# Inverse square roots on GpSimd's power operation in a two-block transformer kernel

### What does this kernel compute?

```python
# block 0
x = x + attn(_ln(x) * (scale1 + 1) + shift1) * gamma1      # _ln: (x - m) / sqrt(v + 1e-6)
#   inside attn, for each of 16 heads of 16 channels:
qn = q / maximum(norm(q), 1e-12) * sm
kn = k / maximum(norm(k), 1e-12)
p = softmax(qn @ kn.T);  o = p @ v
h = gelu_tanh((_ln(x) * (scale2 + 1) + shift2) @ Wfc1.T + bfc1)
x = x + (h @ Wfc2.T + bfc2) * gamma2
# block 1
h = (x - mu) * rsqrt(var + 1e-5) * (1 + scale) + shift
q, k, v = h @ Wq.T, (h @ Wkd.T) @ Wku.T, (h @ Wkd.T) @ Wvu.T
q = q * cos + rotate_half(q) * sin;  k = k * cos + rotate_half(k) * sin
x = x + softmax(windowed(q @ k.T / 4)) @ v @ Wo.T
```

### What was edited?

GpSimd raises the 128x35 tile to the power -0.5 in one instruction per turn; the seed and the nine Newton steps leave VectorE. The variances come before `norm_sums`; the clamp of the norms follows it; the rotary products of C1 move ahead of the mean's shift, the head scales and `tmpA`.

```diff
+            pool.memset(power[:], -0.5).then_inc(p_pool, 1)
+            def inverse_roots(turn):
+                pool.wait_ge(p_pool, 8)
+                pool.wait_ge(roots_done, ROOT_STEPS * (turn + 1) + 8)
+                for stage in ("A1", "M1", "C1"):
+                    if stage in stages(turn):
+                        pool.wait_ge(sems[stage[0], "xn"], turn + 1 - OFF[stage])
+                if "A1" in stages(turn):
+                    wait(pool, sems["A", "qsc"], 2 * turn)
+                pool.tensor_tensor(root[:], rin[:], power[:], ALU.pow).then_inc(powers, 1)
...
                 if "C1" in on_:
                     low("C", b["C1"])
+                if rooting(turn):
+                    inverse_roots(turn)
                 if "A1" in on_:
                     low_parts_A(b["A1"], 0)
...
-                root_step(turn, 9, dve.tensor_scalar(root[:].bitcast(I32), rin[:].bitcast(I32), -0.5, float(RSQRT),
-                                                     ALU.mult, ALU.add))
-            def newton(turn, first, last):
...
-                for k in range(first, last + 1):
-                    dve.wait_ge(roots_done, ROOT_STEPS * (turn + 1) + 9 + k)
-                    if k % 3 == 0:
-                        ins = dve.tensor_tensor(rtmp[:], root[:], root[:], ALU.mult)
-                    elif k % 3 == 1:
-                        ins = dve.scalar_tensor_tensor(rtmp[:], rin[:], -0.5, rtmp[:], ALU.mult, ALU.mult)
-                    else:
-                        ins = dve.scalar_tensor_tensor(root[:], rtmp[:], 1.5, root[:], ALU.add, ALU.mult)
+            def norms(turn):
...
+                root_step(turn, 8, dve.tensor_scalar(rin[:, 3:], rin[:, 3:], NORM2_MIN, None, ALU.max))
+            def shifts(turn):
...
+                dve.wait_ge(powers, turn + 2)
+                root_step(turn, 9, dve.scalar_tensor_tensor(nmr[:], mean[:], -1.0, root[:, 0:3], ALU.mult, ALU.mult))
...
             def head_scales(b):
-                dve.wait_ge(roots_done, ROOT_STEPS * (b + 2))
+                dve.wait_ge(powers, b + 2)
...
                 statistics("M1", turn + 1)
+                variances(turn)
                 if "A1" in on_:
                     norm_sums(b["A1"])
-                variances(turn)
-                newton(turn, 0, 8)
-                if "A1" in on_:
-                    head_scales(b["A1"])
-                    unit_vectors(b["A1"])
+                norms(turn)
                 if "C1" in on_:
                     rotate_sin(b["C1"])
                     rotate_cos(b["C1"])
+                shifts(turn)
+                if "A1" in on_:
+                    head_scales(b["A1"])
+                    unit_vectors(b["A1"])
                 if "A1" in on_:
                     dup_A(b["A1"])
```

More of the change, by code:

```diff
@@ L57 @@
 LOOP_END = PEEL + (NB - 1 - PEEL) // 2 * 2
-RSQRT = 0x5F3759DF
+NORM2_MIN = 1e-24 * WS * WS
 def block_pair(nc, x, cond_t, mask, wqkv, qbias, vbias, sml, wproj, bproj, wada, bada_row, bada_col,
@@ L142, in block_pair @@
         root = sb("root", [128, 3 + 2 * H])
-        rtmp = sb("rtmp", [128, 3 + 2 * H])
+        power = sb("power", [128, 3 + 2 * H])
         nmr = sb("nmr", [128, 3])
@@ L199, in block_pair @@
         roots_done = sem("roots")
+        powers = sem("inverse_roots")
         c_in = {s: sem(f"{s}_max_rows_in") for s in "AC"}
@@ L257, in turns, with rooting @@
                 body(t, t % 2)
+        def rooting(turn):
+            return any(s in stages(turn + 1) for s in ("A1", "M1", "C1")) or "A1" in stages(turn)
         def at(b):
@@ L419, in turn_pool @@
                     low_gelu(b["M1"])
+            inverse_roots(-1)
             turns(pool, turn_pool)
@@ L709, in norm_sums @@
                 dve.tensor_reduce(rin[:, 3:], heads16(sq[:]), AX.X, ALU.add).then_inc(sems["A", "n2"], 1)
-            def rooting(turn):
-                return any(s in stages(turn + 1) for s in ("A1", "M1", "C1")) or "A1" in stages(turn)
             def root_step(turn, n, ins):
@@ L735, in variances @@
                 root_step(turn, 5, dve.scalar_tensor_tensor(msq[:], msq[:], 1.0 / C, eps[:], ALU.mult, ALU.add))
+                ready = root_step(turn, 6, dve.tensor_tensor(mdif[:], mdif[:], mdif[:], ALU.mult))
+                dve.wait_ge(roots_done, ready)
+                root_step(turn, 7, dve.scalar_tensor_tensor(rin[:, 0:3], mdif[:], 0.25, msq[:], ALU.mult, ALU.add))
+            def norms(turn):
+                if not rooting(turn):
+                    return
                 if "A1" in stages(turn):
@@ L737, in variances @@
                     dve.wait_ge(sems["A", "n2"], turn + 1)
[L739 to L746, removed]
@@ L769, in _ @@
             variances(-1)
-            newton(-1, 0, 8)
+            norms(-1)
+            shifts(-1)
             ada_ps = G[:, 1, 0:12 * NB].rearrange("p (k b) -> p k b", b=NB)
@@ L949, in turn_dve @@
                 statistics("M1", turn + 1)
+                variances(turn)
                 if "A1" in on_:
                     norm_sums(b["A1"])
-                variances(turn)
-                newton(turn, 0, 8)
+                norms(turn)
+                if "C1" in on_:
+                    rotate_sin(b["C1"])
+                    rotate_cos(b["C1"])
+                shifts(turn)
                 if "A1" in on_:
@@ L956, in turn_dve @@
                     unit_vectors(b["A1"])
-                if "C1" in on_:
-                    rotate_sin(b["C1"])
-                    rotate_cos(b["C1"])
                 if "A1" in on_:
@@ L1315 @@
 KT = 8
-ROOT_STEPS = 19
+ROOT_STEPS = 9
 SM_MIN = 5
```

### Where does the old version spend its time?

How to read it: one execution, slowest core, us unless ns; L and a number is a source line. 1 busy time by engine, 2 the same in 40 slices (tenths; PEclk the granted TensorE clock), 3 DMA queues, 4 the chain that set the end, 5 groups by cost and what they waited for, 6 DMA issues and landing times. The chain is left out here.

```text
span 497.2 us, 11845 instructions
## 1 busy us (share of the span) xinstructions
PE 396.8 (80%) x3981; PEld 261.2 (53%) x3981; DVE 349.9 (70%) x973; ACT 306.1 (62%) x643; POOL 153.8 (31%) x203
## 2 busy tenths in 40 slices
PE   1278475849596989998999989898989989887666
PEld 0254243546473756666665657575756657454222
DVE  3525577574749697979788897979797976776431
ACT  1012333464757697978788796969797776873322
POOL 1001021214233333534343525253433424323100
PEclk9999766778788999999999999999999999998877
DMA  7920101101010100101010101101010101000000
GB/s 228 372 96 5 43 2 43 45 1 44 0 46 1 40 6 4 54 4 55 4 54 1 53 11 43 32 23 53 3 55 3 54 3 35 32 13 2 13 11 22
DMA packets 14566, 20.01 MB, mean 40 GB/s; under 512 B 3188, under 2 KB 9368, under 8 KB 14264
## 3 DMA queue, kind: packets, MB, share of 16 engines
q1 hardware_dynamic: 12582, 17.17, 10.6%
q10 hardware_dynamic: 1938, 2.24, 1.4%
HBM read 16.98 MB, written 2.16 MB: 39 GB/s over the span
## 5 line engine op out<-in xcount | busy, mean ns | idle before, releaser
L508 ACT ACTIVATE p_all<-scores 128x1024 f32<-128x1024 f32 x64 | 65.8, 1066 | 14.0 <-PE scores L1090 14.0
L380 POOL TENSOR_TENSOR stkA<-tmpA,stkA 128x256 f16<-128x256 f32 x32 | 21.4, 689 | 118.5 <-ACT stkA L513 118.5
L393 POOL TENSOR_TENSOR gl<-z,gh 128x1024 f16<-128x1024 f32 x16 | 34.1, 2131 | 61.4 <-ACT gh L543 57.6
L527 ACT ACTIVATE u<-general,b_fc 128x128 f32<-128x128 f32 x128 | 37.0, 385 | 11.4 <-PE general L1150 11.4
L885 DVE TENSOR_REDUCE mx_A<-scores 128x8 f32<-128x1024 f32 x32 | 37.7, 1219 | 2.9 <-PE scores L1075 1.3
L495 ACT ACTIVATE sq<-general 128x512 f32<-128x512 f32 x16 | 9.6, 597 | 48.3 <-PE general L1165 48.3
L885 DVE TENSOR_REDUCE mx_C<-scores 128x8 f32<-128x1024 f32 x32 | 37.6, 1215 | 0.2
L1137 PE MATMUL general<-w_fc2h,gh 128*128 128x256 f16 x128 | 36.2, 283 | 1.2 <-POOL gl L393 1.2
L1150 PE MATMUL general<-xh_M,w_fc1h 128*128 128x128 f16 x256 | 35.4, 220 | 1.3 <-POOL xl_M L358 0.7
L1137 PE MATMUL general<-w_fc2h,gl 128*128 128x256 f16 x128 | 36.0, 281 | 0.0
L1137 PE MATMUL general<-w_fc2l,gh 128*128 128x256 f16 x128 | 35.9, 281 | 0.0
(11 more groups left out here) (201 smaller groups left out, 1147.6 us busy)
## 6 DMA issues: line engine op xcount, KB each, us to landing
gb_A<-gamma_rows SPq DMA_DIRECT2D x16, 256.0 KB, 3.2
gb_M<-gamma_rows SPq DMA_DIRECT2D x16, 256.0 KB, 3.5
raw_fc<-in_wfc SPq DMA_DIRECT2D x2, 1024.0 KB, 9.6
out<-x_res SPq DMA_DIRECT2D x16, 128.0 KB, 1.7
x_res<-in_x SPq DMA_DIRECT2D x1, 1792.0 KB, 16.4
p_all<-in_wada SPq DMA_DIRECT2D x4, 256.0 KB, 8.4
p_all<-in_wada SPq DMA_DIRECT2D x2, 512.0 KB, 8.9
raw_qkv<-in_wqkv ACTq DMA_DIRECT2D x1, 768.0 KB, 8.2
```

What stands on the lines that cost most here:

```text
L380: pool.tensor_tensor(stkA[:, k, :, 16 + 16 * k:32 + 16 * k], tmpA[:].rearrange("p (k h d) -> p k h d", k=2, d=D)[:, k], stkA[:, k, :, 0:16 ...
L393: pool.tensor_tensor(GLo[:], Z[:], GH[:], ALU.subtract).then_inc(sems["M", "glo"], 1)
L508: act.activation(P[stage][:, k], S[k][:], ACT.Exp).then_inc(sems[stage, f"e{k}"], 1)
L527: ins = act.activation(U[:, k, :], G[:, BANK["fc1" + ab], (k % 4) * 128:(k % 4 + 1) * 128], ACT.Identity, bias=b_fc1[:, k:k + 1], scale=1. ...
```

### How fast was the old version?

| | before |
|---|---|
| PE busy | 396.8 us (80%) |
| DVE busy | 349.9 us (70%) |
| ACT busy | 306.1 us (62%) |
| POOL busy | 153.8 us (31%) |
| one Newton step (L757, L759, L761), 63 of each | 195 ns |
| GpSimd subtraction, 128x256 (L380) / 128x1024 (L393) | 689 / 2131 ns |
| TensorE idle before L1192 until `tmpA`, whole span | 16.6 us in 5 waits |
| the same from 150 to 340 us (full turns) | 1.3 us in 1 wait |

### What was expected?

TensorE, almost never idle in full turns and waiting for tmpA in early ones, was taken to bound the kernel. From 497.6 us, +7.7 for eleven full turns and -2 for four early turns gave 503 us, range 496 to 514.

### What happened to the run time?

Slower: a run takes 14.4% more time than it did.

The changed kernel takes 568.71 us (568.04 to 569.63, four runs) against 498.0 us before (497.43 to 499.39, four runs as well): the ratio is 1.144, with a 95% interval of 1.140 to 1.148. It is 71 us slower; 503 us were forecast.

A forecast was written before the change was run, and what follows sets the result against it.

The forecast's parts named there:

- The price of the power: One power on GpSimd per turn, which no row prices: guessed at 2 to 2.5 us.
- a floor of 0.25 us: Least time of the power on GpSimd: 35 elements cost about 0.25 us as a subtraction.
- Up to about 3 us hide behind the rotary products in the full turns: In full turns a power up to about 3 us hides behind the rotary products; beyond that it adds in every turn.
- Early turns gain 2.7 us minus the power: Each of four early turns, where TensorE waits for tmpA, gains 2.7 us minus the power: -2 us in all.
- 0.9 us plus the power: Early turns: time left after the change from the end of the norm sums to tmpA, against 3.64 us before.
- Only early and full turns decide: Two kinds of turn settle the time: eleven full turns (+7.7 us) and four early ones (-2 us).
- The new order costs 0.7 us in each full turn: In eleven full turns, rotary products ahead of tmpA delay it 0.7 to 0.9 us; charged 0.7 each, +7.7 us.

### Why the prediction failed

The main cause of the 71 us is the duration of the power itself: 5.98 us for 128x35 elements on GpSimd, 21 times, with VectorE waiting for it each time (82.8 us in all) and TensorE behind VectorE. With a multiplication of 0.26 us in its place (the inverse roots left out) and everything else of the change kept, the kernel takes 493.99 us, 0.7% less than the 497.06 us of the kernel before on the same chip (ratio 0.990 to 0.997).

Three kinds of turn are told apart below. In full turns the first attention, the perceptron and the second attention are all live; early turns lack the second attention and its rotary products; late turns lack the first attention and so have no heads to scale. `tmpA` is the scaled queries and keys of the first attention, which TensorE needs next.

- *The price of the power.* The prediction guessed 2 to 2.5 us from a floor of 0.25 us, as no row had a power. This is the step that failed most. The floor was right (the multiplication takes 0.26 us), the guess too low by a factor of 2.4 to 3: 5.98 us were measured. The Trainium skill, "Trainium Architecture — The Big Picture", section "The software stack", says that many of this engine's operations are dispatched to software handlers, and: "This is why some ops have surprising latency." The trace agrees as to the latency, 0.26 and 5.98 us for two operations on the same tile and engine; that a handler is the reason no run shows.
- *A loading cost, which could have been a rival.* The Trainium skill, "GPSIMD Engine Reference", section "2.1 Instruction dispatch", gives about 6 us for the first call of a newly loaded routine. That is not what the 5.98 us are: all 21 powers take 5.97 to 5.99 us, and where the first power ran over three columns only, it took 0.86 us. Whether a load was hidden ahead of the first power, while GpSimd waited 11 us for its operand, is not shown.
- *Up to about 3 us hide behind the rotary products in the full turns.* This held. With a power of 3.38 us over nineteen columns a full turn takes 23.98 us, 0.36 us more than with the multiplication; with 5.98 us it takes 27.19 us. The prediction's own rule, 0.7 us for the new order plus what exceeds 3 us, gives 3.7 us a turn for the measured power, and 3.87 were measured. That the two are so close is partly luck: about half of the 3.87 are longer products, for which the prediction had no term. Behind a wait of 2.29 us the granted clock fell from 1.00 to 0.50, and the same sixteen transposes lasted 1.89 us, not 1.07. That split is read from the profile; no run took the clock apart from the wait.
- *Early turns gain 2.7 us minus the power.* The delay was right: from the end of the norm sums to `tmpA` were 6.73 us, where 0.9 us plus the power (6.88) was forecast, and three early turns took 9.7 us longer, where the rule with 5.98 us gives 9.8. So the gain became a loss. On the side of the gain the rule promises too much: with a multiplication of 0.26 us the same three turns took 62.4 us against 66.4 before, 1.3 us a turn and not 2.4.
- *Only early and full turns decide.* This step failed too. In the late turns no heads are scaled, but the mean's shift still stands in VectorE's order ahead of the sum of the rotary products and waits 3.3 to 4.8 us for a power over 35 columns, of which three are needed. TensorE then stands 13.8 us in four waits behind VectorE, and the stretch of the late turns grew by 16.5 us. With the power narrowed to three columns in the turns without heads the kernel took 552.21 us, and that stretch went back from 130.14 to 113.12 us (113.60 before the change).
- *The new order costs 0.7 us in each full turn.* The sign was right, the size half: with a multiplication for the power the rotary products in front cost 0.35 us a turn (236.20 against 232.66 us in ten turns). This term, 7.7 us, was the whole reason of the forecast that the kernel would get slower. It did get slower, but by the power, through what the prediction named only as a condition (beyond 3 us it adds in every turn); that the direction came out right is in part luck.

With 5.98 us put into its rules the forecast would have been 497.6 + 3.7 x 11 + 3.3 x 4 = 551 us; the late turns' 16.5 us make it about 568. So one price and one overlooked wait explain the difference, with the reservation that the lower clock is counted in by a rule that didn't know of it.

### What carries over to other kernels?

Before arithmetic is moved to another engine, measure the price of that one operation at its own width; the price of a neighbouring operation on that engine was only a floor here. Then compare it with what can run during it: up to that much it cost little in this kernel, above it all of it lay on the path, and TensorE's clock fell behind the wait as well. Look also at who stands behind the wait in program order, in the turns too that don't use the result's larger part, and narrow the operation there. And ask first what the move can win at best: with a multiplication of 0.26 us in place of the seed and the nine Newton steps, and the old order of VectorE's work, ten full turns took 232.66 us against 233.18 before, so 1.75 us a turn less of VectorE's busy time (196.51 to 179.03 us in the ten) were worth 0.05 us a turn there.

### What did the runs show of the hardware?

A power on GpSimd took 0.86 us for 128x3, 3.38 us for 128x19 and 5.98 us for 128x35 elements: 0.16 us for each column, (5.98 - 0.86) / 32, and about 0.4 us beside. A subtraction with f16 results costs 1.9 ns a column on the same engine, (2131 - 689) / 768. In a full turn a standstill of TensorE of 2.29 us ahead of the values' product was followed by stretches at a granted clock of 0.69, 0.50 and 0.63, 8.3 us in all, before it was back at 1.00, and in the next turn one of 2.20 us by 5.9 us at 0.60 and 0.81, in a kernel whose full turns ran at 0.99 before the change.
